# Recurrence, folded weight products, gate in the values, and operand addresses in a one-core model kernel

## What was changed

In the recurrence the exponential arguments come from one difference; the numerator and denominator are both divided by the current step's weight. Its arrays hold both chunks, all its products are on VectorE, and GpSimd has no part in it. For the last attention two products of weights and the products of ctx with them are made early, stored in DRAM and loaded back later; queries and the output projection then need no matmul of their own, and the split passes are gone there. The gate of layer 1 is multiplied into a copy of the values. The layer norms ahead of layers 1 and 6 run in two halves. Buffers of 512 bytes or more start at multiples of 128 bytes, and some at 1024.

```diff
--- before.py
+++ after.py
...
+            if size >= 512:
+                at[0] = (at[0] + ALIGN - 1) // ALIGN * ALIGN
...
+        at[0] = (at[0] + WIDE - 1) // WIDE * WIDE
...
+            sp.wait_ge(fold_evac, KC * 2)
+            sp.dma_start(d["keys3"].rearrange("k p t -> p k t"), MST[:]).then_inc(fold_stored, 16)
+            sp.wait_ge(fold_evac, KC * 2 + PAIRS + 2)
+            sp.dma_start(d["pairs3"].rearrange("m p k n -> p m k n"), PST[:]).then_inc(fold_stored, 16)
+
             sp.wait_ge(scales_ready, 1)
+            sp.wait_ge(fold_stored, 2 * 16)
...
+            for c in range(KC):
+                load(KK[:, c, :, 0:P], d["keys3"][c].rearrange("p (b t) -> p b t", b=B), fold_back)
+            load(PW[:], d["pairs3"].rearrange("m p k n -> p m k n"), fold_back)
...
-            for k in range(KC):
-                v = CTXT[:, k, :].rearrange("p (b t) -> p b t", b=B)
-                pool.wait_ge(wkv_scan, k + 1)
-                if k:
-                    pool.wait_ge(yT_ready, k)
-                nc.gpsimd.tensor_tensor(EB2[:, :, 1:SEG], KP[:, k, :, 1:SEG], PP[:, :, 1:SEG], ALU.subtract).then_inc(wkv_arg2, 1)
-                pool.wait_ge(ctxT_loaded, 16)
-                pool.wait_ge(wkv_exp, 4 * k + 2)
-                if k:
-                    pool.wait_ge(yT_ready, k)
-                nc.gpsimd.tensor_tensor(EV[:, :, 1:SEG], EB2[:, :, 1:SEG], v, ALU.mult).then_inc(wkv_ev, 1)
-                pool.wait_ge(wkv_exp, 4 * k + 4)
-                nc.gpsimd.tensor_tensor(QM[:], E2[:], v, ALU.mult).then_inc(wkv_n2, 1)
-                if k == 0:
-
-                    pool.wait_ge(ctx_loaded, 16)
-                    for b in range(B):
-                        nc.gpsimd.tensor_copy(V1[:, b, :, 0:DH], CTX[:, b, :].rearrange("p (h e) -> p h e", h=HEADS)).then_inc(v1_ready, 1)
...
+            nc.scalar.preload_act_table_set("natural_log_exp_and_others")
...
-            for k in range(KC):
-                for i, t in enumerate((EB1[:, :, 1:SEG], EB2[:, :, 1:SEG], E1[:], E2[:])):
-                    act.wait_ge((wkv_arg, wkv_arg2)[i == 1], 3 * k + (1, 0, 2, 3)[i] if i != 1 else k + 1)
-                    nc.scalar.activation(t, t, ACT.Exp).then_inc(wkv_exp, 1)
-                if k == 0:
-                    keys_l2(2)
-                    keys_l2(3)
-
+            def state_exps(k):
+
+                old, new = EB1[:, k, :, 1:SEG], EB2[:, k, :, 1:SEG]
+                act.wait_ge(wkv_old, k + 1)
+                nc.scalar.activation(old, old, ACT.Exp).then_inc(wkv_exp, 1)
+                act.wait_ge(wkv_new, k + 1)
+                nc.scalar.activation(new, new, ACT.Exp, scale=-1.0).then_inc(wkv_exp, 1)
+                nc.scalar.activation(RATIO[:, k], RATIO[:, k], ACT.Exp, bias=NTF[:, k:k + 1]).then_inc(wkv_exp, 1)
+
+            act.wait_ge(decay_ready, 1)
+            state_exps(0)
+            keys_l2(2)
+            keys_l2(3)
+            state_exps(1)
+
+            def values_l2(pairs):
+
+                for j in pairs:
+                    act.wait_ge(kv2_psum, KC * 2 + j + 1)
+                    nc.scalar.activation(V2[:, 2 * j:2 * j + 2, :, 0:DH],
+                                         ps[:, V2_BANKS[j], :].rearrange("p (b h e) -> p b h e", b=2, h=HEADS), ACT.Copy).then_inc(kv2_ready, 1)
+
+            def reciprocal_guess(k):
+
+                guess = EB1[:, k, :, 1:SEG]
                 act.wait_ge(wkv_den, k + 1)
-                nc.scalar.activation(E2[:], BB[:, :, 0:P], ACT.Ln).then_inc(wkv_guess, 1)
+                nc.scalar.activation(guess, BB[:, k, :, 0:P], ACT.Ln, bias=ONES[:, 0:1]).then_inc(wkv_guess, 1)
                 act.wait_ge(wkv_guess, 2 * k + 1)
-                nc.scalar.activation(E2[:], E2[:], ACT.Exp, scale=-1.0).then_inc(wkv_guess, 1)
-                if k == 0:
-
-                    act.wait_ge(v1_ready, 2)
-                    for j in range(PAIRS):
-                        act.wait_ge(kv2_psum, KC * 2 + j + 1)
-                        nc.scalar.activation(V2[:, 2 * j:2 * j + 2, :, 0:DH],
-                                             ps[:, V2_BANKS[j], :].rearrange("p (b h e) -> p b h e", b=2, h=HEADS), ACT.Copy).then_inc(kv2_ready, 1)
-            act.wait_ge(gw_loaded, 16)
-            nc.scalar.activation(GWH[:], GW[:], ACT.Copy).then_inc(gw_hi, 1)
+                nc.scalar.activation(guess, guess, ACT.Exp, scale=-1.0).then_inc(wkv_guess, 1)
+
+            def keys_folded(chunks):
+
+                for i in chunks:
+                    c, g = i // 2, i % 2
+                    act.wait_ge(fold_psum, i + 1)
+                    nc.scalar.activation(MST[:, c, g * NB:(g + 1) * NB], ps[:, 2 + i, :], ACT.Copy).then_inc(fold_evac, 1)
+
+            act.wait_ge(v1_ready, 2)
+            values_l2(FIRST_HALF)
+            act.wait_ge(ctx_loaded, 16)
+            for j in range(PAIRS):
+                nc.scalar.activation(V1[:, 2 * j:2 * j + 2, :, 0:DH], CTX[:, 2 * j:2 * j + 2, :].rearrange("p b (h e) -> p b h e", h=HEADS),
+                                     ACT.Copy, scale=TG[:, 1:2]).then_inc(v1_ready, 1)
+            reciprocal_guess(0)
+            values_l2(SECOND_HALF)
+            keys_folded((0, 1))
+            reciprocal_guess(1)
+            keys_folded((2, 3))
...
+            act.wait_ge(v1_ready, 2 + PAIRS)
+            for j in range(PAIRS):
+                act.wait_ge(fold_psum, KC * 2 + j + 1)
+                nc.scalar.activation(CTX[:, 2 * j:2 * j + 2, :].rearrange("p b c -> p (b c)"), ps[:, V2_BANKS[j], :], ACT.Copy).then_inc(fold_evac, 1)
...
+            pair_folded(0)
+            split_hi(1, FIRST_HALF)
+            pair_folded(1)
+            split_hi(1, SECOND_HALF)
+            act.wait_ge(fold_stored, 2 * 16)
...
+            nc.vector.tensor_scalar(NTF[:], TF[:], -1.0, None, ALU.mult).then_inc(decay_ready, 1)
             dve.wait_ge(consts_ready, 8)
             for k in range(KC):
                 link(nc.vector.tensor_scalar(WS[:, k, :, 1:SEG], WS[:, k, :, 1:SEG], NW[:, k:k + 1], None, ALU.mult))
 
+            dve.wait_ge(lnT_done, PAIRS)
             for k in range(KC):
-                if k == 0:
-                    dve.wait_ge(lnT_done, PAIRS)
-                key = KP[:, k, :, 1:SEG]
-                before, after = PP[:, :, 0:P], PP[:, :, 1:SEG]
-                if k:
-                    dve.wait_ge(wkv_arg2, k)
                 nc.vector.tensor_tensor_scan(PP[:].rearrange("p b c -> p (b c)"), WS[:, k].rearrange("p b c -> p (b c)"),
                                              KP[:, k].rearrange("p b c -> p (b c)"), 0.0, ALU.add, ALU.max).then_inc(wkv_scan, 1)
                 dve.wait_ge(wkv_scan, k + 1)
-                nc.vector.scalar_tensor_tensor(EB1[:, :, 1:SEG], before, NW[:, k:k + 1], after, ALU.add, ALU.subtract).then_inc(wkv_arg, 1)
-                link(nc.vector.scalar_tensor_tensor(QM[:], key, TF[:, k:k + 1], before, ALU.add, ALU.max))
-                nc.vector.tensor_tensor(E1[:], before, QM[:], ALU.subtract).then_inc(wkv_arg, 1)
-                nc.vector.scalar_tensor_tensor(E2[:], key, TF[:, k:k + 1], QM[:], ALU.add, ALU.subtract).then_inc(wkv_arg, 1)
-                dve.wait_ge(wkv_exp, 4 * k + 2)
-                link(nc.vector.tensor_tensor_scan(BB[:].rearrange("p b c -> p (b c)"), EB1[:].rearrange("p b c -> p (b c)"),
-                                                  EB2[:].rearrange("p b c -> p (b c)"), 0.0, ALU.mult, ALU.add))
-                dve.wait_ge(wkv_ev, k + 1)
-                link(nc.vector.tensor_tensor_scan(AA[:].rearrange("p b c -> p (b c)"), EB1[:].rearrange("p b c -> p (b c)"),
-                                                  EV[:].rearrange("p b c -> p (b c)"), 0.0, ALU.mult, ALU.add))
-                dve.wait_ge(wkv_exp, 4 * k + 4)
-                link(nc.vector.tensor_tensor(BB[:, :, 0:P], BB[:, :, 0:P], E1[:], ALU.mult))
-                dve.wait_ge(wkv_n2, k + 1)
-                nc.vector.tensor_tensor(BB[:, :, 0:P], BB[:, :, 0:P], E2[:], ALU.add).then_inc(wkv_den, 1)
-                link(nc.vector.tensor_tensor(AA[:, :, 0:P], AA[:, :, 0:P], E1[:], ALU.mult))
-                link(nc.vector.tensor_tensor(AA[:, :, 0:P], AA[:, :, 0:P], QM[:], ALU.add))
-
+                link(nc.vector.tensor_tensor(RATIO[:, k], PP[:, :, 0:P], KP[:, k, :, 1:SEG], ALU.subtract))
+                nc.vector.tensor_scalar(EB1[:, k, :, 1:SEG], RATIO[:, k], NW[:, k:k + 1], 0.0, ALU.add, ALU.min).then_inc(wkv_old, 1)
+                nc.vector.tensor_scalar(EB2[:, k, :, 1:SEG], RATIO[:, k], NW[:, k:k + 1], 0.0, ALU.add, ALU.max).then_inc(wkv_new, 1)
+
+            def values(k):
+                return CTXT[:, k, :].rearrange("p (b t) -> p b t", b=B)
+
+            def flat(t, k):
+                return t[:, k].rearrange("p b c -> p (b c)")
+
+            dve.wait_ge(ctxT_loaded, 16)
+            for k in range(KC):
+                new = EB2[:, k, :, 1:SEG]
+                dve.wait_ge(wkv_exp, 3 * k + 2)
```

(199 more changed lines are left out.)

88 lines of the change are left out of this document (38 added, 50 removed).

## What the kernel has to compute

```python
# L0: per batch and channel, a scan over 128 steps, k = layernorm(x), v = ctx
ww = u + kt
q = jnp.maximum(pp, ww)
e1 = jnp.exp(pp - q)
e2 = jnp.exp(ww - q)
y_t = (e1 * aa + e2 * vt) / (e1 * bb + e2)
ww2 = pp + w
q2 = jnp.maximum(ww2, kt)
e1b = jnp.exp(ww2 - q2)
e2b = jnp.exp(kt - q2)
new_carry = (e1b * aa + e2b * vt, e1b * bb + e2b, q2)
...
# L1: 16 heads of 16, causal, keys and values both ctx; x = x + tanh(g_xattn[1]) * out
scores = jnp.einsum('bhqd,bhkd->bhqk', q, kj) * SCALE
...
# L3: one head of 256
q = jnp.einsum('bsd,ed->bse', x, wq)
k_new = jnp.einsum('bsd,ed->bse', x, wk)
v_new = jnp.einsum('bsd,ed->bse', x, wv)
k = jnp.concatenate([k_cache, k_new], axis=1)
v = jnp.concatenate([v_cache, v_new], axis=1)
scores = jnp.einsum('bqd,bkd->bqk', q, k) * scale
attn = jax.nn.softmax(scores, axis=-1)
out = jnp.einsum('bqk,bkd->bqd', attn, v)
return jnp.einsum('bqd,ed->bqe', out, wo)
```

## Where the time went without the edit

| what | value |
|---|---|
| median of 3 runs | 764.29 us (760.82 to 764.59) |
| the profiled execution | 759.61 us |
| its span | 757.9 us |
| PE busy | 611.6 us (81%) |
| DVE busy | 550.4 us (73%) |
| ACT busy, POOL busy | 323.6 us, 328.4 us (43% each) |
| granted TensorE clock, mean | 0.916 |
| DVE busy in 20 to 60 us of the span | 9.93, 8.97, 9.86 and 9.93 of each 10 us |
| PE busy in 30 to 70 us of the span | 3.23, 0.00, 0.00 and 0.71 of each 10 us |
| granted clock in 40 to 80 us, in 80 to 92 us | 0.50, 0.95 |
| L1114 (DVE, 128x1024), mean | 3200 ns |
| L1116 (DVE scan, 128x1032), L1108 (DVE scan) | 2294 ns, 2308 ns |
| L1099 (DVE tensor_scalar, 128x1024) | 754 ns |
| DVE busy in 128 to 155 us of the span | 24.52 of 27 us |

### One profiled run, no edit

How to read it: one execution, slowest core, us unless ns; L and a number is a source line. 1 busy time by engine, 2 the same in 40 slices (tenths; PEclk the granted TensorE clock), 3 DMA queues, 4 the chain that set the end, 5 groups by cost and what they waited for, 6 DMA issues and landing times.

```text
span 757.9 us, 9981 instructions
## 1 busy us (share of the span) xinstructions
PE 611.6 (81%) x3345; PEld 441.1 (58%) x3345; DVE 550.4 (73%) x908; ACT 323.6 (43%) x501; POOL 328.4 (43%) x273
## 2 busy tenths in 40 slices
PE   5702898878687999999999999995897474799657
PEld 3401675444466788888888888873454232688425
DVE  6998867898775656466565756549799789935895
ACT  2533543676433333333333433332576274424143
POOL 5731242323223666566656665632234437400163
PEclk9955899999789999999999999996999888989878
DMA  7700000700011533323333342001000000000001
GB/s 262 232 0 1 0 1 5 299 1 1 23 63 49 188 120 138 124 97 135 119 126 118 118 145 97 29 0 56 2 1 1 1 0 1 1 1 1 0 0 56
DMA packets 23896, 49.47 MB, mean 65 GB/s; under 512 B 3139, under 2 KB 13461, under 8 KB 23477
## 3 DMA queue, kind: packets, MB, share of 16 engines
q1 hardware_dynamic: 23860, 49.02, 18.9%
HBM read 47.82 MB, written 1.19 MB: 65 GB/s over the span
## 4 chain that ended last, share of the span: by engine, by line
PE 54%; DVE 22%; ACT 5%; issue 4%; POOL 2%; POOLq 0%; ACTq 0%; DVEq 0%
PE ps L1787 24%; PE ps L1796 11%; DVE EX L1228 3%; DVE MX L1224 3%; DVE LN L1068 2%; PE ps L1655 2%; PE ps L1691 2%; PE ps L1926 2%; PE ps L1642 2%; ACT EX L877 1%; DVE T L1557 1%; PE ps L1582 1%; PE ps L1893 1%; DVE ST L1050 1%; PE ps L1995 1%
## 5 line engine op out<-in xcount | busy, mean ns | idle before, releaser
L710 POOL TENSOR_TENSOR HE<-HE,CE 128x512 f32<-128x512 f32 x64 | 103.4, 1617 | 108.8 <-DVE HE L1340 102.4
L1340 DVE TENSOR_TENSOR HE<-SGE,ps 128x512 f32<-128x512 f32 x68 | 46.4, 682 | 90.9 <-ACT SGE L901 90.8
L901 ACT ACTIVATE SGE<-ps 128x512 f32<-128x512 f32 x68 | 40.8, 600 | 161.2 <-PE ps L1787 161.2
L1787 PE MATMUL ps<-LH,WH 128*128 128x512 f32 x272 | 86.0, 397 | 2.6 <-DVE HE L1340 2.6
L1787 PE MATMUL ps<-LL,WH 128*128 128x512 f32 x272 | 86.1, 397 | 0.0
L1787 PE MATMUL ps<-LH,WL 128*128 128x512 f32 x272 | 85.9, 396 | 0.0
L1346 DVE TENSOR_TENSOR HLE<-HE,HHE 128x512 fp32r<-128x512 f32 x64 | 50.9, 795 | 16.4 <-ACT HHE L908 16.4
L1787 PEld LDWEIGHTS ps<-LH,WH 128*128 128x128 f32 x272 | 51.0, 188 | 15.2 <-issue 3.4
L1582 PE MATMUL ps<-IDENT,LN 128*128 128x128 f32 x128 | 26.3, 368 | 41.0 <-DVE LN L1068 20.7
L1787 PEld LDWEIGHTS ps<-LH,WL 128*128 128x128 f32 x272 | 51.4, 189 | 12.8
L1787 PEld LDWEIGHTS ps<-LL,WH 128*128 128x128 f32 x272 | 51.2, 188 | 12.5
(11 more groups left out here) (312 smaller groups left out, 1399.7 us busy)
## 6 DMA issues: line engine op xcount, KB each, us to landing
CE<-comb SPq DMA_DIRECT2D x32, 512.0 KB, 4.0
RAWE<-in_moe SPq DMA_DIRECT2D x34, 384.0 KB, 4.4
W2F<-in_w SPq DMA_DIRECT2D x1, 3072.0 KB, 12.4
W2S<-in_w SPq DMA_DIRECT2D x8, 384.0 KB, 4.4
RAWGU<-in_wgu SPq DMA_DIRECT2D x1, 1408.0 KB, 6.6
X<-in_x SPq DMA_DIRECT2D x2, 512.0 KB, 4.0
CTXT<-in_ctxT SPq DMA_DIRECT2D x1, 1024.0 KB, 5.7
CTX<-in_ctx SPq DMA_DIRECT2D x1, 1024.0 KB, 9.0
```

Of the source, the lines that this page charges most:

```text
L710: nc.gpsimd.tensor_tensor(HE[:, g], HE[:, g], CE[:, slot, g * NB:(g + 1) * NB], ALU.mult).then_inc(ce_done, 1)
L901: nc.scalar.activation(SGE[:, q], ps[:, 2 * q, :], ACT.Silu).then_inc(silu_done, 1)
L1340: nc.vector.tensor_tensor(HE[:, q], SGE[:, q], ps[:, 2 * q + 1, :], ALU.mult).then_inc(up_done, 1)
L1787: last = nc.tensor.matmul(ps[:, 2 * q + m, :], w[:, slot, (2 * m + k) * P:(2 * m + k + 1) * P], x[:, k, g * NB:(g + 1) * NB], start=n == 0 ...
```

## On the chip

Run time went down by 5.8%.

| | before | after |
|---|---|---|
| median of 4 runs | 762.56 us (760.31 to 764.59) | 716.25 us (713.91 to 719.95) |
| ratio of the runs | | 0.9422, 95% interval 0.9388 to 0.9457 |
| the profiled execution, its span | 759.61, 757.9 us | 715.8, 713.7 us |
| PE, DVE, ACT, POOL busy | 611.6, 550.4, 323.6, 328.4 us | 605.9, 517.2, 320.7, 297.5 us |
| granted TensorE clock, mean | 0.916 | 0.95 |

The kernel is 46.3 us faster. To see where, the program is cut at a mark that every layer has: GpSimd's second power operation of a layer norm (RS), which starts when the moments of its last batches are there. These are those operations in the timeline of GpSimd, of the kernel before and then of the new one (start us, us, instruction); that of the very first norm starts at 8.14 and 8.05 us.

A forecast was written before the change was run, and what follows sets the result against it. It took three successive stretches as bound by one engine each, VectorE in the recurrence; 18 + 2.5 + 4 + 12 - 3 = 33.5 us off 764.3 gave 731 us, range 718 to 744.

The forecast's parts named there:

- the recurrence on VectorE: VectorE-bound recurrence: two chunks fall from some 27 to some 18 us each without GpSimd beside them, about 18 us back.
- The cost of the early products: Ahead of the layer-0 feed-forward: weight products and ScalarE's wait for their store may cost 3 us.
- the half norms: Two layer norms: their earlier half returns 2 to 3 us, entered in the sum as 2.5.
- Layer 1, predicted 4 us: Layer 1, where VectorE is the limit: 16 gate multiplications of 280 ns leave it, 4 us less.
- The last attention, predicted 12 us: Last attention: key and value projections alone, 7 us less; loop batches at VectorE's 2.1 us against 2.84, 5 us less.
- from the new addresses I expect nothing: Buffer addresses: no gain, since the expert matmuls already run near 0.22 us each.

## Afterwards

### Why the prediction was right, and where it was short

The forecast was 731 us, from 764.3, by a sum of 33.5 us. The median went from 762.56 to 716.25 us, 46.3 less; the median itself lies 1.75 us under the forecast range of 718 to 744, and the ratio of 0.9422, applied to the 764.3 that the forecast started from, gives 720.1. The direction and the main terms were right, and the sum was some 11 to 13 us short. In the two traces, whose spans differ by 44.2 us, what came beyond the sum was 6.0 us in the experts, which were put at nothing, 3.2 in the last attention, 2.6 in layer 1 and 1.8 in the recurrence by itself; the early weight products with the half norms took 3.4 us more than was allowed for.

**Main cause: the recurrence on VectorE, predicted 18 us.** With the new recurrence alone in the old kernel, the time fell by 20.7 us, from 760.75 to 740.07. The reason given was contention: three of VectorE's operations ran at 3.2 to 4.3 us where their size gives 1.2 to 2.3, while GpSimd worked beside them. The excess is 2.0 + 2.3 + 2.0 us a chunk, 12.4 for two. The other 7 us of the 19.8 in the trace are fewer and cheaper operations, and some 2 us in which VectorE had waited for ScalarE's guess of the reciprocal (0.9 and 1.2 us). That it is contention is shown by the converse: eight useless GpSimd products beside the new recurrence made its stretch 16.5 us and the kernel 17.5 us longer, and a tensor_scalar took 2840 ns for 748. The Trainium skill ("SBUF — State Buffer", section "SBUF: two separate sides") says that VectorE and GpSimd take a shared port pair by an exclusive lock, when VectorE has two SBUF inputs or is in a two-port mode. The trace agrees: scans and subtractions with two inputs and a tensor_scalar were all held up, by about 2 us each time, until GpSimd's product had ended.

**The cost of the early products was predicted at 3 us, and the half norms at 2.5 us the other way.** Together they should have cost 0.5 us, and they cost 3.9: next to the kernel with the new recurrence alone, the new kernel's recurrence stretch is 1.7 us longer and its layer-0 feed-forward took 54.8 us for 52.6. First matmuls of that layer began 12.9 us after the recurrence's last product, where it had been 11.8 and was 11.3 with the recurrence alone: the last batch's update came after the first half's norm and the weight products, so the half norm does not show there. ScalarE then stood idle from 62.87 to 65.03 us, waiting by its code for the second store, which took 2.7 us from issue to landing, and began its first sigmoid 3.5 us after the first matmul, for 2.3 with the recurrence alone: 1.1 us are that wait. In the kernels tried with the early products this stretch took 53.3 to 53.5 us where the clock was 1.00, 54.8 at 0.97 and 56.2 at 0.94; which of the two is the cause is not shown.

**Layer 1, predicted 4 us, was right in its mechanism.** Sixteen multiplications of 280 ns are 4.5 us, and with the gate put back on VectorE the stretch grew by 4.5 us. It had shrunk by 6.6; the other 2.1 us lie in two places where, by the traces, TensorE's granted clock was 0.74 and 0.60 before and 1.00 with the gate put back. The forecast had no term for that.

**The last attention, predicted 12 us, gave 15.2: its terms were rounded down, and the loop had another limit.** For the projections the forecast's own figures, 18.25 us less three quarters of 13.7, give 8.0 us, which it wrote as 7; 18.25 us became 10.4 behind the norm's second half, 7.9 less, and 0.9 us more came from the norm ahead of them. For the loop its own figures, 2.84 less 2.1 us for eight batches, give 5.9 us, which it wrote as 5. The 2.1 us were VectorE's; the batches came every 1.95 us, which is TensorE's time, as the 2.84 us had been, and TensorE waited for VectorE only once, 2.2 us before the last batch. The loop gave 6.4 us. All this was read from the two traces; no experiment took it apart. The stretch was the same 38.3 us in all kernels tried with the new last attention, with the old addresses too.

**The step that failed: "from the new addresses I expect nothing".** It was argued that expert matmuls near 0.22 us each have nothing left to give. They took 2.80 us per twelve, 233 ns each, and take 2.72, 227 ns; over the loop that is the largest term that the forecast left out. With the old addresses in the new kernel the time rose from 716.25 to 721.23 us and the experts' stretch by 6.5 us; with only the normed tokens 128 bytes past a multiple of 1024 the stretch rose by 5.1. "Near 0.22" stood for 0.233, and 2.4% of a loop of some 275 us almost without a gap is worth more than many whole operations.

The sum of what was measured, by the trace: 18.1 for the recurrence less 2.2 in the feed-forward behind it, 6.6 in layer 1, 6.0 in the experts, 15.2 in the last attention and 0.5 elsewhere make 44.2 us of span.

### What to carry to other kernels

Where VectorE bounds a stretch, a two-input product handed to GpSimd may cost VectorE more than doing it itself: here each of six cost it some 2.1 us, and the same product takes VectorE 1.23. Compare the duration of equal operations with and without GpSimd beside them before calling it offloaded, and look at single operations, since a record contains the wait for the other engine. In a stretch where TensorE has no gap, divide a block of the chain by its matmuls and compare kernels to the nanosecond; 6 to 7 ns each were 6 us here. And try the address of the moving operand at a multiple of 1024 bytes where it is cheap, since 128 alone gave almost nothing.

### What the runs showed of the hardware that was not expected

- With operands at addresses that differ only in their place relative to 1024 bytes, fp32r matmuls of 512 columns at a granted clock of 1.00 took 233 ns (moving operand 128 bytes past) or 227 ns (at a multiple). With the hidden values as moving operand a block of six took 1.38 us at 448 past, 1.39 at 512 past and 1.36 at a multiple. The whole stretch of the experts took 307.0 to 308.2 us in three kernels with all at multiples, and 312.2 to 313.5 us in five kernels without. Why is open. The Trainium skill ("SBUF — State Buffer", section "Operand start alignment") asks that an operand start at a multiple of its element size, or the compiler refuses the kernel; every address here meets that.
- One GpSimd product of two 128x1024 operands held VectorE up by about 2.0 us, although it was 2.7 to 4.2 us long in its record. That is not less than its work: in strict turns, VectorE's operation ended its own time after GpSimd's had ended (a scan 2.17 us after), and GpSimd's ended 2.14 us after VectorE's, so the eight products' 25.7 us contain some 9 us of waiting for VectorE. The same page of the Trainium skill, in the section on the two sides, has the loser blocked for the whole instruction, and the trace agrees.
- The same shows on small operations: in layer 1 an update of 128x128 took 0.29 us, and 1.03 to 1.12 us the three times that it was issued just after a GpSimd product of 1.04 us.
- GpSimd's copies of 128x256 in the kernel before took 0.40 us while VectorE stood idle and 1.39 us beside its operations, which took 1.24 to 1.48 us for 1.23: a copy of a quarter of the size cost VectorE 0.0 to 0.25 us.
